# Written-out VectorE and ScalarE orders for the first eight tiles, and a reordered output projection

### What does this kernel compute?

```python
xn = layernorm(x)                      # x: (2, 4096, 2048)
q, k = rope(xn @ Wq.T), rope(xn @ Wk.T)   # 16 heads, two halves of 64
v = xn @ Wv.T
attn = softmax(q1 k1) v - lam * softmax(q2 k2) v
attn = rmsnorm(attn) * gamma * (1 - LAMBDA_INIT)
ffn = (silu(xn @ gate.T * gs) * (xn @ up.T * us)) @ down.T * ds
return x + attn @ Wo.T + ffn
```

### What does the change do?

Five edits. VectorE's and ScalarE's work for the first ten entries of `ORDER` is written out by hand, with `turned`, `unit`, `rotate` and `squares` holding the bodies of the loops as they were; a dummy Ln runs ahead of the first `rstd`. The third weight pair is asked for when tile 7 has landed, not tile 6. The Wo loads 4 to 9 wait until the first three `part2` blocks have landed. The last output chunk is computed, added and stored in two halves of 512 columns. The rest of the kernel is as it was.

```diff
@@ gpsimd @@
             if n < 3:
-                gp.wait_ge(xpre_in[(1, 3, 6)[n]], 16)
+                gp.wait_ge(xpre_in[(1, 3, 7)[n]], 16)
...
                 gp.wait_ge(e_sum, NB)
+                for r in range(3):
+                    gp.wait_ge(p2_in[r], 16)
@@ tensor, output projection @@
+            if och < 15:
+                for k in range(KCH):
+                    for half in range(2):
+                        mm = pe.matmul(...)
+                mm.then_inc(o_proj, 1)
+            else:
                 for half in range(2):
-                    mm = pe.matmul(...)
-            mm.then_inc(o_proj, 1)
+                    for k in range(KCH):
+                        mm = pe.matmul(...)
+                    mm.then_inc(o_proj, 1)
@@ scalar @@
         ac.wait_ge(consts_set, 1)
+        ac.activation(lnv[:, 0:1], eps_col[:], AF.Ln).then_inc(ln_log, 1)
         rstd(0)
+        turned(0)
         rstd(1)
-        for item in ORDER:
+        rstd(2)
+        turned(1)
+        rstd(3)
+        turned(2)
+        turned(3)
+        rstd(4)
+        rstd(5)
+        unit(0)
+        turned(4)
+        turned(5)
+        rstd(6)
+        unit(1)
+        turned(6)
+        rstd(7)
+        turned(7)
+        rstd(8)
+        rstd(9)
+        for item in ORDER[10:]:
             if item[0] == "ln":
...
+                turned(item[1])
+                if item[1] + 2 < 32:
+                    rstd(item[1] + 2)
             else:
...
+                unit(item[1])
@@ vector @@
-        first = [o for o in ORDER[:9] if o[0] == "ln"]
-        first += [o for o in ORDER[:9] if o[0] == "u"]
-        stats(0)
-        stats(1)
-        apply(0)
-        for item in first + ORDER[9:]:
-            if item[0] == "ln":
-                i = item[1]
-                if i + 2 < 32:
-                    stats(i + 2)
-                if i + 1 < 32:
-                    apply(i + 1)
-                continue
-            _, u, p, t = item
+        stats(0)
+        apply(0)
+        stats(1)
+        stats(2)
+        apply(1)
+        stats(3)
+        apply(2)
+        apply(3)
+        stats(4)
+        apply(4)
+        stats(5)
+        apply(5)
+        squares(0)
+        stats(6)
+        apply(6)
+        stats(7)
+        apply(7)
+        rotate(0, 0)
+        rotate(1, 0)
+        squares(1)
+        stats(8)
+        stats(9)
+        apply(8)
+        for item in ORDER[10:]:
...
+            rotate(u, t)
+            squares(u)
@@ vector, output projection @@
-            ve.wait_ge(o_proj, och + 1)
             ve.wait_ge(p2_in[s], 16 * (och // 3 + 1))
...
+            if och < 15:
+                ve.wait_ge(o_proj, och + 1)
+                ve.tensor_tensor(...)
+            else:
+                for half in range(2):
+                    c0 = s * 1024 + half * 512
+                    ve.wait_ge(o_proj, och + 1 + half)
+                    ve.tensor_tensor(osb[:, c0:c0 + 512], ps[:, half * 512:(half + 1) * 512], p2b[:, c0:c0 + 512],
+                                     ALU.add).then_inc(o_step, 1)
@@ sync: the last chunk's store is issued in the same two halves @@
```

More of the change, by code:

```diff
@@ L574, in _ @@
                 o = och - 3
-                sp.wait_ge(o_step, o + 1)
-                sp.dma_start(out=outT[o * 128:(o + 1) * 128, :],
-                             in_=osb[:, s * 1024:(s + 1) * 1024]).then_inc(out_out[s], 16)
+                if o < 15:
+                    sp.wait_ge(o_step, o + 1)
+                    sp.dma_start(out=outT[o * 128:(o + 1) * 128, :],
+                                 in_=osb[:, s * 1024:(s + 1) * 1024]).then_inc(out_out[s], 16)
+                else:
+                    for half in range(2):
+                        sp.wait_ge(o_step, o + 1 + half)
+                        sp.dma_start(out=outT[o * 128:(o + 1) * 128, half * 512:(half + 1) * 512],
+                                     in_=osb[:, s * 1024 + half * 512:s * 1024 + (half + 1) * 512]
+                                     ).then_inc(out_out[s], 16)
             if och < 16:
@@ L581, in _ @@
         for s in range(3):
-            sp.wait_ge(out_out[s], 16 * (6 if s == 0 else 5))
+            sp.wait_ge(out_out[s], 16 * (7 if s == 0 else 5))
     @block.gpsimd
@@ L847, in _ @@
                 pe.wait_ge(o_step, och - 2)
-            for k in range(KCH):
-                for half in range(2):
-                    mm = pe.matmul(ps[:, half * 512:(half + 1) * 512], wt[:, w0 + k * 128:w0 + (k + 1) * 128],
-                                   xn_all[:, k * 1024 + half * 512:k * 1024 + (half + 1) * 512],
-                                   start=(k == 0), stop=(k == 15))
-            mm.then_inc(o_proj, 1)
+            if och < 15:
+                for k in range(KCH):
+                    for half in range(2):
+                        mm = pe.matmul(ps[:, half * 512:(half + 1) * 512], wt[:, w0 + k * 128:w0 + (k + 1) * 128],
+                                       xn_all[:, k * 1024 + half * 512:k * 1024 + (half + 1) * 512],
+                                       start=(k == 0), stop=(k == 15))
+                mm.then_inc(o_proj, 1)
+            else:
+                for half in range(2):
+                    for k in range(KCH):
+                        mm = pe.matmul(ps[:, half * 512:(half + 1) * 512], wt[:, w0 + k * 128:w0 + (k + 1) * 128],
+                                       xn_all[:, k * 1024 + half * 512:k * 1024 + (half + 1) * 512],
+                                       start=(k == 0), stop=(k == 15))
+                    mm.then_inc(o_proj, 1)
     @block.scalar
@@ L859, in rstd, with turned @@
             ac.wait_ge(bn_done, i + 1)
+            if i < 2:
+                ac.wait_ge(ln_log, i + 1)
             ac.activation(lnv[:, s:s + 1], mv[:, 2 * s + 1:2 * s + 2], AF.Ln, bias=eps_col[:]).then_inc(ln_log, 1)
-            ac.wait_ge(ln_log, i + 1)
+            ac.wait_ge(ln_log, i + 2)
             ac.activation(rs[:, s:s + 1], lnv[:, s:s + 1], AF.Exp, scale=-0.5).then_inc(ln_rstd, 1)
+        def turned(i):
+            c, off = i // 8, (i % 8) * 128
+            for half in range(2):
+                ac.wait_ge(ln_turned, 2 * i + half + 1)
+                x0 = c * 16384 + half * 8192
+                ac.activation(xn_all[:, x0:x0 + 8192].rearrange("p (k t) -> p k t", k=8)[:, :, off:off + 128],
+                              ps_t[:, half * 1024:(half + 1) * 1024].rearrange("p (k t) -> p k t", k=8),
+                              AF.Copy).then_inc(ln_stored, 1)
@@ new lines, in unit @@
+        def unit(u):
+            par = u % 2
+            raw = kraw[:, par * 1024:(par + 1) * 1024]
+            ac.wait_ge(u_proj, u + 1)
+            if u >= 2:
+                ac.wait_ge(rope_mul, 2 * (u - 1))
+                ac.wait_ge(u_squared, u - 1)
+            ac.activation(raw, ps_a[:, par * 1024:(par + 1) * 1024], AF.Copy).then_inc(u_copied, 1)
+            ac.wait_ge(u_copied, u + 1)
+            if u >= 1:
+                ac.wait_ge(sq_sum, u)
+            ac.activation(sqk[:], raw, AF.Square).then_inc(u_squared, 1)
@@ L864, in _ @@
         ac.wait_ge(consts_set, 1)
+        ac.activation(lnv[:, 0:1], eps_col[:], AF.Ln).then_inc(ln_log, 1)
         rstd(0)
+        turned(0)
         rstd(1)
-        for item in ORDER:
-            if item[0] == "ln":
-                i = item[1]
[L870 to L876, removed]
-                if i + 2 < 32:
-                    rstd(i + 2)
-            else:
[L880 to L891, removed]
@@ L968, in stats @@
                 ve.wait_ge(ln_applied, i - 1)
-                ve.wait_ge(ln_log, i - 1)
+                ve.wait_ge(ln_log, i)
             ve.bn_aggr(mv[:, 2 * s:2 * s + 2], bnst[:, s * 24:(s + 1) * 24]).then_inc(bn_done, 1)
@@ L979, in apply, with rotate @@
                              ALU.subtract, ALU.mult).then_inc(ln_applied, 1)
-        first = [o for o in ORDER[:9] if o[0] == "ln"]
-        first += [o for o in ORDER[:9] if o[0] == "u"]
-        stats(0)
-        stats(1)
-        apply(0)
-        for item in first + ORDER[9:]:
-            if item[0] == "ln":
-                i = item[1]
-                if i + 2 < 32:
-                    stats(i + 2)
-                if i + 1 < 32:
-                    apply(i + 1)
-                continue
-            _, u, p, t = item
+        def rotate(u, t):
             par = u % 2
@@ L1011, in _, with squares @@
             ve.tensor_tensor(st[:, 512:1024], rt2[:, 0:512], rt1[:, 512:1024], ALU.add).then_inc(rope_out, 1)
+        def squares(u):
             ve.wait_ge(u_squared, u + 1)
@@ L1015, in _ @@
             ve.tensor_tensor(sqs[:], sqk[:, 0:512], sqk[:, 512:1024], ALU.add).then_inc(sq_sum, 1)
+        stats(0)
[22 more added lines that the diff above has]
+        for item in ORDER[10:]:
+            if item[0] == "ln":
+                i = item[1]
+                if i + 2 < 32:
+                    stats(i + 2)
+                if i + 1 < 32:
+                    apply(i + 1)
```

(16 more changed lines are left out.)

### What does the profiler show before the change?

One profiled execution on the slowest core, in us unless ns is written; L12 is line 12 of the kernel. 1 busy time (PEld: TensorE's weight loads), 2 busy tenths in 40 slices (PEclk: granted clock), 3 DMA queues, 4 the chain that ended last, 5 costly groups with the idle time before them and its releaser, 6 DMA issues.

```text
span 3040.0 us, 47237 instructions; the slowest of 8 cores (3031.1 to 3040.0 us)
## 1 busy us (share of the span) xinstructions
PE 2957.7 (97%) x15464; PEld 1205.6 (40%) x15464; DVE 1682.5 (55%) x2327; ACT 1659.7 (55%) x1902; POOL 107.6 (4%) x209
## 2 busy tenths in 40 slices
PE   4999999999999999999999999999999999999999
PEld 2444444444444433333333333333333333333334
DVE  5555543310000047777778766667778778766631
ACT  3444432321111157777777766677777777766610
POOL 0000000000000000000000000000000000000000
PEclk9999999999999999999999999999999999999999
DMA  8865543341241123223233355343133133444566
GB/s 218 168 155 149 142 105 70 77 92 46 73 95 37 40 71 71 44 63 75 44 75 65 77 135 125 84 103 75 30 77 75 35 72 75 106 125 95 110 149 194
DMA packets 111571, 282.66 MB, mean 93 GB/s; under 512 B 12008, under 2 KB 52328, under 8 KB 103144
## 3 DMA queue, kind: packets, MB, share of 16 engines
q0 software_dynamic: 28800, 111.16, 21.9%
q1 hardware_dynamic: 82536, 168.48, 17.9%
HBM read 324.43 MB, written 66.32 MB: 129 GB/s over the span
## 4 chain that ended last, share of the span: by engine, by line
PE 88%; DVE 4%; DMA 3%; issue 3%; ACT 1%; SPq 0%; DVEq 0%; ACTq 0%
PE ps_a L702 18%; PE ps_d L790 18%; PE ps_a L718 15%; PE ps_b L772 14%; PE ps_d L804 10%; PE ps_a L756 8%; PE ps_d L814 2%; DMA p2b<-part 2%; DMA xring<-xt 2%; PE ps_a L850 1%; ACT eb L935 1%; PE ps_b L669 1%; DVE esum L1168 1%; PE ps_d L820 0%; DVE ocp L1137 0%
## 5 line engine op out<-in xcount | busy, mean ns | idle before, releaser
L935 ACT ACTIVATE eb<-ps_a,bias_sb 128x1024 bf16<-128x1024 f32 x1024 | 1083.9, 1110 | 457.4 <-PE ps_a L758 452.5
L790 PE MATMUL ps_d<-xn_all,wgu 128*128 128x512 bf16 x2816 | 667.4, 380 | 1.2 <-DVE uu L1071 0.4
L1168 DVE TENSOR_TENSOR esum<-eb,esum 128x1024 f32<-128x1024 bf16 x480 | 584.7, 1218 | 35.4 <-ACT eb L935 30.2
L702 PE MATMUL ps_a<-xn_all,wring 128*128 128x512 bf16 x2560 | 565.1, 380 | 2.7 <-ACT xn_all L874 2.7
L772 PE MATMUL ps_b<-eb,vt 128*128 128x512 bf16 x2048 | 530.8, 382 | 0.5 <-DVE ocp L1183 0.3
L718 PE MATMUL ps_a<-wvb,xn_all 128*128 128x512 bf16 x2048 | 443.0, 379 | 1.4 <-ACT kraw L887 1.4
L790 PEld LDWEIGHTS ps_d<-xn_all,wgu 128*128 128x128 bf16 x2816 | 275.4, 98 | 335.1 <-issue 7.8
L702 PEld LDWEIGHTS ps_a<-xn_all,wring 128*128 128x128 bf16 x2560 | 245.7, 98 | 288.8 <-issue 7.0
L804 PE MATMUL ps_d<-h_bf,wdn 128*128 128x512 bf16 x1408 | 333.0, 380 | 0.5 <-DVE pout L1078 0.5
L756 PE MATMUL ps_a<-qt,kt 64*128 64x512 bf16 x1024 | 311.1, 382 | 4.4 <-ACT eb L935 3.0
L758 PE MATMUL ps_a<-qt,kt 64*128 64x512 bf16 x1024 | 311.4, 382 | 0.0
(11 more groups left out here) (112 smaller groups left out, 2009.1 us busy)
## 6 DMA issues: line engine op xcount, KB each, us to landing
wgu<-gu POOLq DMA_DIRECT2D x88, 512.0 KB, 7.7
xring<-xt SPq DMA_DIRECT2D x24, 1024.0 KB, 7.1
wdn<-dn POOLq DMA_DIRECT2D x32, 704.0 KB, 8.4
wring<-wk POOLq DMA_DIRECT2D x32, 512.0 KB, 8.8
k_s<-kst SPq DMA_DIRECT2D x64, 256.0 KB, 2.9
kt<-k_s SPq DMA_DIRECT2D x64, 256.0 KB, 5.0
v_s<-vst SPq DMA_DIRECT2D x32, 512.0 KB, 2.9
vt<-v_s SPq DMA_DIRECT2D x16, 1024.0 KB, 9.0
```

What stands on the lines that cost most here:

```text
L702: mm = pe.matmul(dst, wring[:, ws + eo * 2048 + k * 128:ws + eo * 2048 + (k + 1) * 128], xn_all[:, x0:x0 + 512], start=(k == 0), stop=(k = ...
L790: mm = pe.matmul(bank[:], wgu[:, w0 + k * 128:w0 + (k + 1) * 128], xn_all[:, k * 1024 + t * 512:k * 1024 + (t + 1) * 512], start=(k == 0), ...
L935: ac.activation(eb[:, e0:e0 + 1024], ps_s[:, bb * 1024:(bb + 1) * 1024], AF.Exp, bias=bias_sb[:, h:h + 1], scale=0.125).then_inc(e_done, 1)
L1168: ve.tensor_tensor(es[:], eb[:, e0:e0 + 1024], es[:], ALU.add).then_inc(e_sum, 1)
```

### How long did it take before?

| what | value |
|---|---|
| time, median of 3 runs | 3044.67 us (3043.84 to 3564.06) |
| profiled execution, its own time | 3041.56 us |
| profiled span, slowest of 8 cores | 3040.0 us (cores: 3031.1 to 3040.0) |
| PE busy | 2957.7 us, 97% of the span |
| DVE busy | 1682.5 us, 55% |
| ACT busy | 1659.7 us, 55% |
| PE busy in the first of 40 slices (76 us each) | four tenths; in all others 90% or more |
| DMA share, last five slices | four, four, five, six and six tenths |
| chain that ended last | PE 88%, DVE 4%, DMA 3%, issue 3%, ACT 1% |

### Did it help?

New time over old: 0.9975, so close to no change.

The change takes 0.9975 of the time before (95% interval 0.9964 to 0.9985). The medians are 3043.6 us before and 3036.0 us after, so 7.6 us are saved.

The account below looks back on a forecast made before the run. TensorE, busy for 97% of the span, was taken as the bound. About 8.5 us at the start, some 3 from earlier part blocks and about 1 from the halved last addition sum to 12.5: 3032 us, range 3026 to 3039.

Parts of the forecast that it names:

- Step 1: At the start: tile 3 is normalised right behind its statistics, some 5 us earlier; first unit starts near 29.5, not 34.74.
- Step 2: Between second and third unit: only a ScalarE chain of about 9.6 us is left, against 13.0; third starts near 61.
- Step 3: From the third unit on: TensorE runs without gaps, so about 8.5 us are kept to the end.
- Step 4: Output projection: earlier part blocks save some 3 of 4.4 us; halving the last addition and its store gives about 1.
- The way to the other side: Output projection: Wo blocks 4 to 9, asked about 8 us later, land late; waits of some 3 us, near 3050 us.

### Why was the prediction right in its range and too high in its sum?

**The main cause.** The time fell by 7.6 us, from 3043.6 to 3036.0 (ratio 0.9975, 0.9964 to 0.9985), from two places. At the start VectorE no longer waits for the data of tiles 4 and 8 ahead of work that TensorE needs sooner: on the mean of the cores the third projection unit (a unit is 32 matmuls for q or k) starts 5.7 us earlier, and 2.7 us of that reach the output projection (4.3 on core 7, the slowest before). In the output projection the blocks of `part2` (residual plus feed-forward) are fetched ahead of six Wo loads, and the last chunk is added in halves: it takes 114 us on every core where it took 115.2 to 119.7. The new orders at the start alone, with the old output projection, took 3035.8 us against 3039.3 on the same chip (ratio 0.9979 to 0.9999); the new output projection alone took 3036.4 (0.9980 to 1.0001). One of these intervals ends just below no change and the other includes it, so that each place gives something rests on the traces. Together 3.5 and 2.8 are 6.3 us; the whole change, timed again on another chip, gave 6.7. The prediction said 3032 us, 12.5 less than before, in a range of 3026 to 3039; 3036.0 came. The direction and both mechanisms were right; the start was forecast at 8.5 us and kept 3.5, the projection at 4 and gave 2.8. Of the five edits, the dummy Ln and the later third weight pair had no run of their own, and what they are worth is open.

**Step 1: the first unit at 29.5 us.** It forecast that the first projection unit starts as soon as tile 3 is stored. Tile 3 was stored in time, at 29.4 on core 7 (ScalarE's two stores of 27.48 take 1.94 us), but the unit started at 31.4, because the first weight pair landed only then: its row reads [3.47 <-DMA wring<-wq]. The prediction looked at the wait it removed and not at the one that stood right behind it. Asking for the pair one tile earlier removed that wait and did not bring the unit forward: the statistics of tiles 2 and 3 moved from 15.39 and 19.54 to 17.50 and 23.41 on that core, and the first unit to 33.1 on the mean of the cores. The limit there is the DMA engines' throughput, since loads from both queues share them. The Trainium skill, "DMA: Bandwidth & Descriptors", section "Issuing engines are not separate DMA queues", says that DMAs issued by different engines run on the same 16 DMA engines and interleave; the trace agrees, with a DMA share of 0.90 from 0 to 30 us on core 7 already before, and tiles that came 2 to 4 us later.

**Step 2: between the second and the third unit a chain of 9.6 us is left.** Right: on core 7 it took 9.8 us, from 53.2 to 63.0, against 13.0 before. VectorE no longer waits for tile 8 there.

**Step 3: "from there TensorE runs without gaps, so about 8.5 us are kept".** This step failed, and it is the largest error: of the 8.5 us, 2.8 were missing at the third unit already on the mean of the cores, and 3.0 more went after it. The third unit started 5.7 us earlier, but took 9.5 us where it had taken 7.8, so the fourth started 4.0 earlier. On core 7 in the change the granted clock falls from 1.00 to 0.50, which is 2.4 to 1.2 GHz, near 58 us, after TensorE has waited since 54 us for tile 7, and comes back near 68 us: half of the third unit's 9.7 us and more run at half clock. On core 7 the second unit has a stretch of the same kind, 8.69 us instead of 7.07. Before, the longer wait was followed by the same fall, but on core 7 the clock was back when the third unit began (1.00 from 68 us, unit at 69.43), as its windows of 2 us before the change show:

```profile
60.00:62.00 2.00, 0.00 (x0) 0.76 0.00 0
...
66.00:68.00 2.00, 1.90 (x16) 0.53 0.38 131
68.00:70.00 2.00, 0.59 (x4) 1.00 1.31 80
```

In a row stand window, length, TensorE's busy time and matmuls, granted clock, DMA share and GB/s. The prediction read that core alone; on four of the eight cores the third unit was slow before, too (8.4 to 9.2 us). Putting 22 unused matmuls into the wait kept the clock at 1.00; the third unit then took 7.07 us on seven of eight cores, the fourth started 2.9 us earlier than in the change, and the time was 0.9969 of before (0.9956 to 0.9981). That shows the cause of the slow third unit. The Trainium skill, "TensorE: Matmul & The Clock Gate", section "Part 1: The HAM clock gate", says that the throttled clock is the default state and that activity releases it; the trace agrees: the idle stretch ends at 0.50, the filled one at 1.00.

The rest went on the way to the output projection: of the 4.0 us at the fourth unit, 2.7 reached it. The waits in between are the same in both kernels (35.6 to 37.1 us of TensorE's idle time before and 35.3 to 36.3 in a second profiled execution of the change, on the six cores of each whose record holds all matmuls), so the matmuls themselves took longer: 2807.6 us on the mean of these cores, 2806.4 before. The clock behind some of the waits differs: where TensorE idles some 2 us near 1230 us, core 5 kept its clock before and lost it in the change, as its windows of 5 us show.

Before:

```profile
1225.00:1230.00 5.00, 4.82 (x30) 1.00 1.02 162
1230.00:1235.00 5.00, 2.88 (x15) 1.00 0.11 23
```

After, in that second execution of the change:

```profile
1225.00:1230.00 5.00, 2.71 (x11) 0.90 0.31 62
1230.00:1235.00 5.00, 5.00 (x20) 0.75 0.01 3
```

There and near 2150 us the profiles count 7 such falls on eight cores before and 12 after. Each shows as a slice of 25 us at 0.93, so 3.5 us at half speed, or 1.75 us lost. With the fall near 2900 us, which all cores have in both kernels at different lengths, the lost time adds up to 5.2 us a core before and 6.7 after, and the way from the fourth unit to the projection grew by 1.3 us. Three other runs with the new orders at the start lost 6.8 to 7.0 us, and this way was 1.3 to 1.6 us longer in them than before; with the new projection alone 5.9 were lost and it was 0.2 us longer, with the filled wait 5.3 and 0.7. So longer matmuls are shown, and the clock accounts for most of the 1.3 us; why it falls on one core and not on another behind waits of the same length is open, and no run held it there. The prediction also said that almost nothing is to be had between the first 70 us and the last 120. On core 7 before, 35.8 of the 82.3 us of TensorE's gaps stand there, and these falls with them.

**Step 4: some 3 us at the late part block, 1 us at the last chunk.** The mechanism was right: in the trace before, on core 7, the slowest, TensorE waited 2.58 us for a late part block and the chunk behind took 8.75 us, and after the change no core waits. Of the sizes, the last chunk gave 1.2 us (115.2 to 114.0 us on cores that had no such wait), and on core 7 the projection took 5.7 us less, more than the 4 forecast. In the kernel's time the new projection alone gave 2.8, about the mean of the cores (116.7 to 114.0 us): before, three cores had no such wait, and four of the five that had it waited 0.9 to 2.5 us and had no slow chunk behind. The first part block's addition of before, from the timeline of core 7, shows the starting point:

```profile
2921.54 3.28 POOL L658 DMA_DIRECT2D wob<-wo  x6 [51.00 <-DVE pout L1078]
2923.28 2.26 SPq L579 DMA_DIRECT2D p2b<-part  x3
...
2933.91 1.23 DVE L1194 TENSOR_TENSOR osb<-ps_a,p2b 128x1024 f32<-128x1024 f32 x1 [12.97 <-DMA p2b<-part]
```

Six Wo loads went ahead of three part blocks, and the first addition came 10.6 us after its block was asked for. After the change the blocks are asked for at 2918.81 and the first addition runs at 2923.22, released by TensorE. Later blocks still come late for VectorE, which idles 8.27 us ahead of the addition at 2976.49, but no longer late enough to stop TensorE: the 2.58 us wait of core 7 and the slow chunk behind it (8.75 us, where a chunk follows the next after 6.9) are both gone. With the change's other parts kept and only this order undone, six of eight cores waited again, by up to 1.6 us, and the time rose from 3033.2 to 3035.1 us. The last addition fell from 1.23 to 0.69 us.

**The way to the other side**, Wo blocks that come too late and turn the gain into a loss, did not happen: with the loads behind the part blocks no core waited for a Wo block in any run with that order.

### What carries over to other kernels?

After a shortened wait of TensorE, look at the granted clock of the work behind it: a wait that stays long enough for the clock to fall hands part of the gain back, and the gain is to be counted at the first full-speed row after it, on every core and not on one. Before counting a removed wait, find in the trace which transfer would release the engine next; while the DMA engines are full, asking earlier for one load only delays another. Where a final stage has more loads in flight than it needs, put the ones needed first ahead of the bulk, and look at all cores, since the slowest sets the time and only some may wait.

### What did the runs show of the hardware?

The fall of the clock came late: on core 7 in the change TensorE idled from 54.2 us and the windows still read 1.00 up to 58 us. The transposes at 59.71 then took 1.86 us instead of 1.05, and half clock lasted to about 68 us although TensorE was fully busy from 63 us on. With the wait filled by unused matmuls the output projection began at 2912.6 us on the mean of the cores instead of 2916.1, more than the 2.7 us that all the new orders at the start had brought there.
